# Graph attention on eight cores: four equal row blocks, both tests in one ScalarE instruction, low halves on VectorE

## The edit

The rows go in four blocks of 256, the columns in 8 groups of 8 chunks: 32 steps. Statistics run a fixed `AHEAD` = 11 steps ahead of the products. In a step that has both, one ScalarE instruction makes the upper test of step q and the above test of step q - 11 for one chunk: it reads a threshold row and an `s` row that lie in PSUM at a fixed distance (2 x 256 values) and writes both results to the ring `tested`. The low parts move from GpSimd to VectorE; ScalarE makes six of the sixteen groups of WB and WD in place of three. At the start TensorE takes only the three projections of each chunk (`wa_sb`, 3 columns) and not `W` beside them (131 columns), and the first adjacency loads are issued behind all of xT. V is made one step ahead, VectorE tests two chunks of eight from step 16 on, and `xN` has two buffers.

```diff
-BLOCKS = (384, 384, 256)
+NB = 4
+B = ROWS // NB
-CH = 4
+CH = 8
+LEAD = 3
+AHEAD = NG + LEAD
-NV = 3
-NA = 3
+NV = 2
+NR = 3
-PRODUCTS_ON_ACT = (0, 4, 8)
-PRODUCTS_FIRST = 11
+PRODUCTS_ON_ACT = (3, 6, 8, 10, 12, 14)
+ACT_PRODUCT_AFTER = {6: 3, 11: 6, 12: 8, 13: 10, 14: 12, 15: 14}
+H_AFTER_STATS = {1: 3, 3: 4, 5: 5, 7: 6, 8: 7, 10: 8}
+H_BEFORE_MAIN = (8, 10, 12, 14, 16)
+HALF_UNITS = (0, 1, 2, 3, 4, 5, 6, 8, 9, 10, 12, 16, 20, 24, 28, 32)
-DVE_TESTS = 1
+DVE_TESTS = 2
+DVE_TESTS_FROM = 16
+SUMS_STEP, SUMS_CHUNK, LOG_CHUNK = 6, 0, 3
...
-        C = [sb(f"C{n}", [P, NG, CH * BLOCKS[n]], u8) for n in range(2)]
-        above = sb("above", [P, NA, CH * MAXB], u8)
+        C = sb("C", [P, 2, NG, CH * B], u8)
+        tested = sb("tested", [P, NR, CH, 2, B], u8)
+        rows = ps("rows", 3)
+        X_AT, Y_AT = (0, 1024), 512
+        S_AT = (X_AT[1], Y_AT, Y_AT + B, Y_AT)
...
 # sync: loads
-            for q in range(NXP):
-                load_x(q)
-                if q in ADJ_AFTER:
-                    load_adj(ADJ_AFTER.index(q))
+            for q in range(2, NXP):
+                load_x(q)
+            for k in range(NADJ):
+                load_adj(k)
...
 # tensor: order of the work
+            for k in range(AHEAD):
+                stats(k)
+                if k == NG - 1:
+                    sums_to_rows(0)
+                    group_h_until(H_AFTER_STATS[k])
+                    threshold(0)
+                elif k in H_AFTER_STATS:
+                    group_h_until(H_AFTER_STATS[k])
+            for m in range(STEPS):
+                n, j = m // NG, m % NG
+                if m < len(H_BEFORE_MAIN):
+                    group_h_until(H_BEFORE_MAIN[m])
+                if j == SUMS_STEP and n + 1 < NB:
+                    sums_to_rows(n + 1)
+                main(m)
+                if j == SUMS_STEP and n + 1 < NB:
+                    threshold(n + 1)
+                if m + AHEAD < STEPS:
+                    stats(m + AHEAD)
+                if j == 0 and n > 0:
+                    to_rows(n - 1)
...
 # scalar
+            def tests(q):
+                m = q - AHEAD
+                slot = q % NR
+                both = 0 <= m and q < STEPS
+                ...
+                if m >= 0 and m % NG == 0:
+                    act.wait_ge(thr_ready, m // NG + 1)
+                wait(act, masks_ready, min(q - NR, STEPS - 1) + 1)
+                wait(act, t_done, m - NR + 1)
+                for c, k in enumerate(chunks_of_step(q)):
+                    between(q, c)        # copy_sums, log_mantissa, copy_acc, exp_negative
+                    pair = tested[:, slot, c, :, :].bitcast(fp8)
+                    if both and c >= dve_tests(q):
+                        dst, src = pair, pair_rows(m // NG, q // NG)
+                    elif m >= 0:
+                        dst, src = pair[:, above_half(q), :], single_row(X_AT[(m // NG) % 2])
+                    else:
+                        dst, src = pair[:, upper_half(q), :], single_row(S_AT[q // NG])
+                    last = nc.scalar.activation(dst, src, ACT.Relu, scale=BIG, bias=dbig[:, k:k + 1], saturate=False)
+                last.then_inc(tests_done, 1)
...
 # vector
+            def low_parts(i):
+                wait_products(dve, i + 1)
+                cols = slice(h_group(i) * HC, (h_group(i) + 1) * HC)
+                for E, parts in ((WB, WB_parts), (WD, WD_parts)):
+                    last = vec.tensor_tensor(parts[:, cols, :, LOW], E[:, cols, :], parts[:, cols, :, HIGH],
+                                             ALU.subtract)
+                last.then_inc(low_made, 1)
...
+            for q in range(STEPS + AHEAD):
+                m = q - AHEAD
+                n, j = m // NG, m % NG
+                if m >= 0:
+                    cut_masks(m)
+                if m >= 0 and j == SUMS_STEP and n + 1 < NB:
+                    row_factors(n + 1)
+                if q < STEPS:
+                    branch_masks(q)
+                if q + 1 < STEPS:
+                    valid_masks(q + 1)
+                    upper_tests(q + 1)
+                if m >= NG and j in end_of:
+                    end_of[j](n - 1)
+                if q < len(HALF_UNITS):
+                    weights_until(HALF_UNITS[q])
+                if q == NG - 1:
+                    row_factors(0)
+                    row_thresholds(0)
+                if m >= 0 and j == SUMS_STEP and n + 1 < NB:
+                    row_thresholds(n + 1)
...
 # gpsimd
-            for g in range(NG):
-                wait_products(pool, g + 1)
-                for E, parts in ((WB, WB_parts), (WD, WD_parts)):
-                    last = gp.tensor_tensor(parts[:, cols, :, LOW], E[:, cols, :], parts[:, cols, :, HIGH],
-                                            ALU.subtract)
```

More of the change, by code:

```diff
@@ L22 @@
 ROWS = N // CORES
-BLOCKS = (384, 384, 256)
[L24 to L27, removed]
+NB = 4
+B = ROWS // NB
+BLOCKS = (B,) * NB
+FIRST = tuple(n * B for n in range(NB))
+T = B // P
 OWN = ROWS // P
-CH = 4
+CH = 8
 NG = N // (P * CH)
@@ L149, in graph_attention @@
         dbig = sb("dbig", [P, NC], fp32)
-        argB, argA, argC = E1[:, 0, 0:NC], E1[:, 1, 0:OWN], E1[:, 1, OWN:2 * OWN]
+        argB = E1[:, 0, 0:NC]
+        argA, argC, sc, mrow = (E1[:, 1, q * OWN:(q + 1) * OWN] for q in range(4))
         exp_bias = sb("exp_bias", [P, 4], fp32)
@@ L154, in graph_attention @@
         Bt, Dt = BD[:, 0, :], BD[:, 1, :]
[L155 to L173, removed]
+        small = sb("small", [P, 12, T], fp32)
+        zl = sb("zl", [P, T, 3], fp32)
+        bn = sb("bn", [P, T, 6], fp32)
+        mv = sb("mv", [P, T, 2], fp32)
+        vareps = sb("vareps", [P, T], fp32)
+        rstd = sb("rstd", [P, T], fp32)
+        minus_half = sb("minus_half", [P, T], fp32)
+        rows = ps("rows", 3)
+        accA, accC, stat, trA, trC = [ps(b) for b in ("accA", "accC", "stat", "trA", "trC")]
+        X_AT, Y_AT = (0, 1024), 512
+        S_AT = (X_AT[1], Y_AT, Y_AT + B, Y_AT)
+        row_ps = [rows[:, X_AT[n % 2]:X_AT[n % 2] + B].rearrange("p (t m) -> p t m", m=P) for n in range(NB)]
+        sdz_banks = (accA, accC, stat, trA)
+        wa_ps = trC[:, 0:3]
+        wt_loaded = sem("wt_loaded")
         consts_loaded = sem("consts_loaded")
@@ L177, in graph_attention @@
         adj_loaded = [sem(f"adj_loaded{k}") for k in range(NADJ)]
-        xb_loaded = sem("xb_loaded")
-        out_stored = sem("out_stored")
+        xb_loaded = [sem(f"xb_loaded{k}") for k in range(2)]
+        out_stored = [sem(f"out_stored{k}") for k in range(2)]
+        ones_made = sem("ones_made")
         setup_done = sem("setup_done")
@@ L241, in wait, with chunks_of_step, above_half, upper_half @@
                 eng.wait_ge(semaphore, value)
[L243 to L264, removed]
-            wait(eng, prod_act, on_act)
[L266 to L280, removed]
-        def masks_of(k):
[L283 to L287, removed]
+        def chunks_of_step(q):
+            return range((q % NG) * CH, (q % NG + 1) * CH)
+        def above_half(q):
+            m = q - AHEAD
+            return (m // NG) % 2 if m >= 0 else 0
+        def upper_half(q):
+            return 1 - above_half(q)
+        def dve_tests(q):
+            return DVE_TESTS if DVE_TESTS_FROM <= q < STEPS else 0
+        def wait_products(eng, count):
+            on_act = sum(i < count for i in PRODUCTS_ON_ACT)
+            wait(eng, prod_act, on_act)
+            wait(eng, prod_dve, count - on_act)
+        def h_group(i):
+            return (H_FIRST + i) % NH
+        def masks_of(k):
+            return C[:, (k // NG) % 2, k % NG, :]
+        def chunk(buffer, c):
+            return buffer[:, c * B:(c + 1) * B]
+        def by_chunk(ap):
+            return ap.rearrange("p (c m) -> p c m", c=CH)
         def own_rows(tab, n):
-            return tab[:, FIRST[n] // P:FIRST[n] // P + TILES[n]]
+            return tab[:, n * T:(n + 1) * T]
         def over_features(col, tiles):
@@ L325, in _ @@
-            end_of(0)
-            ended = 1
-            for k in range(len(ADJ_AFTER), STEPS):
-                load_adj(k)
[L329 to L336, removed]
+                sp.dma_start(adj[:, k % NADJ, :], adj_blocks[k // NG][k % NG]).then_inc(adj_loaded[k % NADJ], 16)
@@ new lines, in _ @@
+            for k in range(NADJ):
+                load_adj(k)
+            load_own(0)
+            load_own(1)
+            stored = 0
+            for k in range(NADJ, STEPS):
+                load_adj(k)
+                if stored < 2 and k == AHEAD + (stored + 1) * NG + AT_OUT + NADJ + 1:
+                    store(stored)
+                    sp.wait_ge(out_stored[stored % 2], 16 * (stored // 2 + 1))
+                    load_own(stored + 2)
+                    stored += 1
+            for n in range(stored, NB):
+                store(n)
+                if n + 2 < NB:
+                    sp.wait_ge(out_stored[n % 2], 16 * (n // 2 + 1))
+                    load_own(n + 2)
```

(127 more changed lines are left out.)

497 lines of the change are left out of this document (174 added, 323 removed).

## The program it belongs to

```python
h = x @ W                                            # x (8192,128), W (128,128), fp32
e = leaky_relu((h @ a_src)[:, None] + (h @ a_dst)[None, :], 0.2)
valid = (adj > 0) & (h.sum(axis=1) != 0)[None, :]    # adj (8192,8192) int32, mostly 0
att = where(valid, softmax(where(valid, e, -1e9), axis=1), 0)
L = valid.sum(axis=1)
attention = where(att >= 1e-4, att, 0) * L[:, None]  # and 0 where a row's maximum is <= 1e-4
y = elu(h + attention @ h)
out = layernorm(x + y)
```

## Where the time went without the edit

| | before |
|---|---|
| time, median of 2 runs | 241.73 us (241.24 to 242.21) |
| the profiled execution's own time | 242.82 us |
| its span, slowest core (core 2) | 240.6 us |
| spans of the eight cores | 235.0 to 240.6 us |
| mean granted TensorE clock, by core | 0.891 to 0.912 |
| PE busy | 190.7 us (79%), 1448 matmuls |
| VectorE busy | 176.4 us (73%), 408 instructions |
| ScalarE busy | 173.4 us (72%), 400 instructions |
| GpSimd busy | 62.2 us |
| DMA | 39.25 MB, mean 163 GB/s; 296 to 337 GB/s from 6 to 30 us |

### Profiler output for the unedited kernel

One profiled execution on the slowest core, in us unless ns is written; L12 is line 12 of the kernel. 1 busy time (PEld: TensorE's weight loads), 2 busy tenths in 40 slices (PEclk: granted clock), 3 DMA queues, 4 the chain that ended last, 5 costly groups with the idle time before them and its releaser, 6 DMA issues.

```text
span 240.6 us, 4101 instructions; the slowest of 8 cores (235.0 to 240.6 us)
## 1 busy us (share of the span) xinstructions
PE 190.7 (79%) x1448; PEld 124.9 (52%) x1448; DVE 176.4 (73%) x408; ACT 173.4 (72%) x400; POOL 62.2 (26%) x58
## 2 busy tenths in 40 slices
PE   0599571973776379875699999998999999899980
PEld 0579561641554125542355455554555667688860
DVE  0116289999999999999999987389897531876424
ACT  2049928898480799997899198899995736799610
POOL 6000010799897004555300000002120100212101
PEclk9999886598578757999799999999999999999996
DMA  3999939857677987434478645624602000001000
GB/s 66 296 322 328 337 104 342 260 156 241 197 250 256 310 281 295 136 133 150 138 257 320 217 138 166 236 99 148 192 2 65 3 0 0 3 0 35 22 0 23
DMA packets 10804, 39.25 MB, mean 163 GB/s; under 512 B 1184, under 2 KB 3616, under 8 KB 10784
## 3 DMA queue, kind: packets, MB, share of 16 engines
q1 hardware_dynamic: 10784, 39.00, 49.6%
HBM read 38.47 MB, written 0.52 MB: 162 GB/s over the span
## 4 chain that ended last, share of the span: by engine, by line
PE 42%; DVE 27%; issue 11%; DMA 10%; ACT 4%; SPq 3%; DVEq 0%; POOLq 0%; POOL 0%
PE accA L430 19%; PE accC L430 18%; DMA xT_all<-xT 8%; DVE V L606 6%; DVE T L723 4%; DVE WB L714 3%; PE stat L388 3%; DVE C L625 3%; ACT above L510 3%; DVE WD L715 3%; DMA adj<-adj 2%; DVE C L636 2%; SPq L304 2%; SPq L310 1%; DVE E L786 1%
## 5 line engine op out<-in xcount | busy, mean ns | idle before, releaser
L510 ACT ACTIVATE above<-thr,dbig 128x384 fp8e4<-128x384 f32 (+1 forms) x192 | 88.5, 652 | 8.2 <-PE thr L411 5.2
L430 PE MATMUL accA<-T,WB 128*128 128x384 fp8e4 (+1 forms) x384 | 66.2, 317 | 4.4 <-DVE T L723 4.2
L430 PE MATMUL accC<-T,WD 128*128 128x384 fp8e4 (+1 forms) x384 | 64.4, 311 | 0.0
L430 PEld LDWEIGHTS accA<-T,WB 128*128 128x128 bf16 x384 | 36.0, 100 | 28.0 <-issue 11.2
L430 PEld LDWEIGHTS accC<-T,WD 128*128 128x128 bf16 x384 | 38.0, 99 | 18.8 <-issue 1.7
L606 DVE TENSOR_SCALAR V<-adj 128x1536 uint8<-128x1536 int32 (+1 forms) x48 | 45.5, 948 | 0.8 <-DMA adj<-adj 0.8
L723 DVE SCALAR_TENSOR_TENSOR T<-C,above 128x384 uint32<-128x384 uint32 x64 | 33.9, 572 | 10.0 <-ACT above L510 7.1
L871 POOL TENSOR_TENSOR WB<-WB 128x512 bf16<-128x512 f32 x16 | 25.2, 1578 | 34.6 <-DVE WD L715 34.6
L498 ACT ACTIVATE C<-accA,dbig 128x384 fp8e4<-128x384 f32 x64 | 30.9, 715 | 0.0
L636 DVE SCALAR_TENSOR_TENSOR C<-C,V 128x384 uint32<-128x384 uint32 x32 | 30.2, 945 | 0.0
L388 PE MATMUL stat<-C,WE 128*32 128x384 fp8e4 (+1 forms) x256 | 19.3, 403 | 9.3 <-DVE C L636 9.3
(11 more groups left out here) (118 smaller groups left out, 172.4 us busy)
## 6 DMA issues: line engine op xcount, KB each, us to landing
adj<-adj SPq DMA_DIRECT2D x32, 768.0 KB, 6.1
adj<-adj SPq DMA_DIRECT2D x16, 512.0 KB, 3.9
xT_all<-xT SPq DMA_DIRECT2D x8, 512.0 KB, 11.6
E<-x SPq DMA_DIRECT2D x2, 192.0 KB, 11.5
out<-E SPq DMA_DIRECT2D x2, 192.0 KB, 2.6
E<-x SPq DMA_DIRECT2D x1, 128.0 KB, 2.1
out<-E SPq DMA_DIRECT2D x1, 128.0 KB, 1.8
E<-WT SPq DMA_DIRECT2D x1, 64.0 KB, 1.8
```

The source lines that it names most:

```text
L430: last = nc.tensor.matmul(acc[:, 0:BLOCKS[n]], weights[:, g * CH + c, :, part], chunk(masks[:, m % RT, :], m, c).bitcast(fp8), start=(g == ...
L510: last = nc.scalar.activation(chunk(above[:, m % NA, :], m, c).bitcast(fp8), thr[n % 2][:, 0:BLOCKS[n]], ACT.Relu, scale=-BIG, bias=dbig[: ...
```

## On the chip

Slower: a run takes 6.2% more time than it did.

| | before | changed |
|---|---|---|
| time, median | 241.75 us (10 runs) | 257.01 us (11 runs, 255.41 to 260.46) |
| ratio to before | 1 | 1.062, 95% interval 1.058 to 1.066 |
| the profiled execution's own time | 242.82 us | 256.05 us |
| its span, slowest core | 240.6 us | 254.2 us (core 6) |
| PE / VectorE / ScalarE / GpSimd busy | 190.7 / 176.4 / 173.4 / 62.2 us | 202.5 / 167.8 / 178.5 / 21.3 us |

A forecast was written before the change was run, and what follows sets the result against it. Transfers were to bound the kernel until xT is in, VectorE until about 117 us, then TensorE. 112 + 104 + 14 us, plus 7 us of tail, less overlap, gave about 233 us, range 224 to 243.

The forecast's parts named there:

- xT alone is there after 13 us: 6.5 us gained, on the path.: Start: loading xT (4.2 MB) ahead of adjacency groups ends the wait at 13 us, not 19.7 us, gaining 6.5 us.
- VectorE: 15 us regained on C, 19 to 22 us of low parts added.: VectorE stretch: mask operation C regains up to 15 us without GpSimd's low parts; 32 low-part operations cost 19 to 22 us.
- Cuts start near 76 us, then five ramp steps: VectorE stretch: cuts start near 76 us instead of 88, then five steps near 7 us each, ending at 112 us.
- TensorE: 3.5 us of products a step.: TensorE stretch: a step's 32 matmuls take 3.5 us; 27 remaining steps take 94 us, statistics 10 us.
- ScalarE: a pair costs 0.58 us, the sum is as before.: ScalarE tests: a 2 x 256 pair costs 0.58 us; 136 pairs and 208 single tests make 156 us, as before.
- Three boundaries and a tighter VectorE: 10 to 18 us.: Block boundaries, three instead of two, and VectorE at about 4.5 us a step against TensorE's 4.1 cost 10 to 18 us.
- The sum itself: Whole kernel: 112 + 104 + 14, then 7 us of tail, less what overlaps, gives about 233 us.

## Review

### Why the prediction was wrong

I forecast 233 us and the kernel took 257.0. The measured outcome, 15.3 us slower than before, has two main causes. First, the late stretch, from the point where 5 of 32 steps of products are made to the last product, was to have TensorE as its only limit and takes 122.5 us instead of 109.1 us. ScalarE has 98.8 us of work in it instead of 84.5 us, and at each of three block boundaries the engines wait for one another with nothing in hand. With ScalarE's paired tests cut to one test the kernel took 245.5 us, without the round trips at the boundaries 247.7 us. Second, what the new order gains before that point is eaten by a start at half of TensorE's clock (16 projection records took 3.41 us instead of 1.79 us): with 64 columns in the projections instead of 3 (and W loaded first, which that needs) the kernel took 248.0 us. So the start alone does not explain the miss: with it mended the kernel is still 2.8% slower than before, outside the range that I gave.

Point by point:

- *"xT alone is there after 13 us: 6.5 us gained, on the path."* This step failed. The transfer did become shorter, but TensorE's projections were the limit: 3.41 us for eight chunks at a clock of 0.50, against 1.79 us at 1.00. VectorE's tables of the column factors, its first long work, started at 38.7 us, where they had started at 33.1 us before; a gain of 6.5 us came out as a loss of 5.6 us. With 64-column projections they started at 27.4 us, 5.7 us earlier than before, which is close to the gain I had put down. I had taken narrow matmuls for cheap and left TensorE out of the start.
- *VectorE: 15 us regained on C, 19 to 22 us of low parts added.* Borne out: C's mean went from 0.945 to 0.686 us at a third more data, the low parts took 23.5 us. With the low parts put back on GpSimd the time was 256.4 us, no different, while VectorE's mask operations became 11.5 us longer in sum; so this exchange is worth nothing here in either direction.
- *Cuts start near 76 us, then five ramp steps (the first five steps of products) near 7 us each, to 112 us.* This failed with the start. The cuts started at 82.9 us (71.6 us with 64-column projections, which is ahead of the forecast), and the five steps took 7.9 us each, up to 123.7 us. That is 11.7 us late; with 64-column projections it was 113.9 us, 1.9 us late. What sets the ramp's pace was isolated only in part. With the paired tests cut to one test the five steps took 37.0 to 37.3 us on six of eight cores and 38.2 and 40.6 us on the other two, where they had taken 39.2 to 40.9 us. With the low parts on GpSimd they took 39.8 to 40.3 us, the same as without.
- *TensorE: 3.5 us of products a step.* Right: 1.75 us for each of the two groups of 16 matmuls, and 0.55 us of statistics.
- *ScalarE: a pair costs 0.58 us, the sum is as before.* Eight pairs took 4.25 us, 0.53 us each; ScalarE's busy time was 178.5 us against 173.4, with three more groups of products. The sum was nearly right, but I counted it over the whole kernel. Where it falls matters: up to the point of equal products ScalarE had done 88.1 us before the change and 78.9 us after it, and 14.3 us more remained for the late stretch. TensorE stood for 8.6 us there waiting for cut masks, which waited for the tests, against 1.8 us before. With the pair shortened to one test the kernel took 245.5 us and TensorE's wait fell to 1.9 us.
- *Three boundaries and a tighter VectorE: 10 to 18 us.* The size was right: the late stretch of 122.5 us is 94.5 us of products, 8.8 us of statistics, some 3 us of transposes and 16 us more. Of these 16 us, 10.9 us are TensorE's waits (8.6 us for cut masks, 2.3 us for thresholds), and 1.7 us went to a low clock in the products of the first step, behind a wait of 2.9 us; the remaining 4 us lie in small gaps that were not traced. The reason was only half right: ScalarE, and not VectorE, was the tight engine, as VectorE itself waited 24.9 us for tests. What I had left undone is the comparison: I put 118 us down for this stretch, and the kernel before, with the same products ahead of it, needed 109.1 us. So the forecast of a gain rested wholly on reaching that point at 112 us, 11.7 us earlier than the kernel before; the changed kernel reached it at the same 123.7 us.
- The sum itself: its terms come to 237 us, and I took 4 us off for an overlap that no row showed. They are parts of a span, and the median time is 2.8 us above the slowest core's span, which I had not added. Without these two slips the sum would have been about 240 us, hardly a gain on 241.7 us. With 11.7 us at the end of the ramp, 4.5 us of late stretch and 1 us of tail, the 4 us and the 2.8 us make up the 24 us missed.

The chain of the changed kernel across one boundary (start us, us, engine and line) shows how the engines take turns:

```profile
129.01 0.55 PE stat L374 x16
129.56 0.38 PE rows L384 x2
...
129.97 0.24 DVE zl L653
...
131.65 0.15 DVE small L676
...
132.33 1.22 DVE V L587
133.54 0.52 DVE tested L594 x2
...
134.37 0.17 DVE small L688
...
134.59 0.45 PE rows L391 x2
...
135.43 3.93 ACT tested L533 x7
...
140.29 2.11 ACT tested L533 x4
```

The last statistics of the next block end at 129.6 us, the thresholds are there at 135.0 us, and only then can ScalarE make the tests of the next block that need them. 2.2 us of that way are C, V and two tests (131.8 to 134.0 us) that stand between the factors and the threshold in VectorE's order. What a VectorE order without them between would bring was not tried. With ScalarE's logarithm moved from behind chunk 3 to behind chunk 7 of its step the kernel took 256.3 us, no different; half of its wait of 8.4 us only moved to its wait for the threshold. The round trips and ScalarE's load are separate losses. From the products of step 5 to those of step 31 (of 32 steps, counted from 0), on cores with TensorE at full clock in step 5, the changed kernel took 117.3 us, without the round trips 110.4 us, with the pairs cut to one test 109.5 us, and with both 103.4 us. With both and the projections at 64 columns the kernel took 231.9 us, with the round trips and half of the pairs' work left out.

How much of the loss comes from each single choice (the fixed lead, the third boundary, the two tests tied to one semaphore) was not taken apart further. That the earlier order did more in advance is shown at the point of equal products, where it had 39% of its statistics left (by matmul columns) and the changed kernel half of them. That the fixed lead of 11 steps is what moved this work into the late stretch is argued from that and not shown: a longer or varying lead in four equal blocks was not run. The edits above leave out work that the kernel before does too, so they show where the time goes and not what a complete kernel would take.

### What to carry to other kernels

Count each engine's work by stage, and ask at a point of equal progress how much of it is left: nearly equal totals (173.4 and 178.5 us of ScalarE here) hid 14 us moved into the stretch where another engine should be the limit. A change that shrinks a matmul's columns may save nothing and can cost half of the clock while such matmuls run: read the granted clock and the distance between equal instructions. Before an edit is said to have done nothing to a stage, read the stage on all eight cores: on the profiled core alone the clock hid what the shorter tests did to the ramp. A round trip from row sums to thresholds costs most when no engine has work in hand, so put work in hand ahead of it, not between its steps.

### What the hardware showed that I had not expected

- TensorE, busy without a gap with 3-column fp32 matmuls and their 128-column weight loads, went from a granted clock of 1.00 to 0.50 on core 0; with 64 columns in their place 16 records took 1.79 us instead of 3.41 us on all eight cores, from the third group on, at a granted clock of 1.00.
- At full clock 3, 64 and 131 columns cost the same, 112 ns a record (1.79 us for 16; six records of 131 columns start 0.67 us apart as a group in the kernel before).
- The recorded clock can say 1.00 where the work runs at half rate: four of the eight cores of the changed kernel show it through the projections.
- Waits of the same length can end at either clock level: behind 2.98 us without work core 0 made 32 products in 6.45 us at 0.50, behind 2.94 us core 1 made them in 3.58 us at 1.00. The spread of the cores in the late stretch, 117.2 to 120.2 us, goes with step 5 alone (4.4 to 7.3 us).
- ScalarE's instruction over 2 x 256 values took 0.53 us, one over 256 values 0.37 us and one over 384 values 0.475 us: the second row of a pair costs 0.16 us, less than the 0.21 us that the two single sizes would give for 256 more values.
